# Computing the first feed-forward product beside the scans, and keeping it in device memory

## The diff under test

h1 is computed in the backward half of the scan stage (jobs 4 to 7), two units a tile, 128 units in all. A unit is 8 matmuls of one 128-feature block of W1 and one chunk of 512 tokens into the bank `pw`, one relu on ScalarE, and a store to a scratch tensor `h1_scr`. One unit follows group 1 of a tile in program order, the other follows group 3. W1 comes back from its scratch tensor a block at a time (`w1f`). In the last stage the first product is gone, W2 is held whole in SBUF (`w2q_sb`), and h1 is loaded in slots of 128x512. To make room in the scan stage, `wdt_sb` holds one direction and is loaded again after job 3's last use, and `qst` has one slot.

```diff
@@ new in the scan stage @@
+            def pump_h1(nu):
+                for _ in range(nu):
+                    q = h1s["q"]
...
+                    ft, c = q // NCH, q % NCH
+                    fpar = ft % 2
+                    if c == 0:
+                        prev_mm = h1s["mmft"].get(ft - 2)
+                        if prev_mm:
+                            b.wait("sync", sPE, prev_mm)
+                        b.wait("sync", sQs, qstate["stv"][7 * NKD + ft // 4])
+                        h1s["vld"][ft] = b.dma("sync", sW1f[fpar],
+                            w1f[:, fpar * NKD * P:(fpar + 1) * NKD * P],
+                            w1q_scr[0:NKD, :, ft * P:(ft + 1) * P]
+                            .transpose([1, 0, 2]))
+                        b.wait("tensor", sW1f[fpar], h1s["vld"][ft])
+                    pr = h1s["relu"].get(q - 1)
+                    wv = mk["wout_ev"].get(NKD - 1)
+                    tgt = max(pr or 0, wv or 0)
+                    if tgt:
+                        b.wait("tensor", sA, tgt)
+                    for k in range(NKD):
...
+                                 e.matmul(out=o, lhsT=w, rhs=r, start=st, stop=sp),
+                                 sPE if lastk else None)
+                    h1s["mmft"][ft] = v
+                    b.wait("scalar", sPE, v)
+                    pst = h1s["stv"].get(q - 2)
+                    if pst:
+                        b.wait("scalar", sH1p[q % 2], pst)
+                    h1s["relu"][q] = b.op("scalar", lambda e,
...
+                        e.activation(out=o, in_=pb[:], func=AF.Relu, bias=bc), sA)
+                    b.wait("sync", sA, h1s["relu"][q])
+                    h1s["stv"][q] = b.dma("sync", sH1p[q % 2],
+                                          h1_scr[ft][:, c * TC:(c + 1) * TC],
+                                          h1st[:, (q % 2) * TC:(q % 2 + 1) * TC])
@@ emit_B_et @@
                     if g == 1:
                         if j < 7 and et >= 1:
                             emit_A_evac_u(j + 1, et - 1)
                         pump_quant(1)
+                        if j >= 4:
+                            pump_h1(1)
@@
                     if g == 3:
                         if j < 7 and et >= 1:
                             emit_A_evac_z(j + 1, et - 1)
+                        if j >= 4:
+                            pump_h1(1)
@@ last stage: removed @@
-            for k in range(NKD):
-                b.dma("sync", sBulkH, w1q_sb[:, k * FF:(k + 1) * FF], w1q_scr[k])
...
-                for ft in range(NFT):
...
-                    for k in range(NKD):
...
-                                 w=w1q_sb[:, k * FF + ft * P:k * FF + (ft + 1) * P],
-                                 r=xn_sl(k, t0, TC), st=(k == 0), sp=last:
@@ last stage: added @@
+            for hl in range(2):
+                for fp in range(NFT // 4):
+                    fpp = hl * (NFT // 4) + fp
+                    v = b.dma("sync", sW2s[hl],
+                              w2q_sb[:, 2 * fpp * D:(2 * fpp + 2) * D],
+                              w2q_scr[2 * fpp:2 * fpp + 2].transpose([1, 0, 2]))
...
+                for ft in range(NFT):
+                    par = ft % 2
...
+                    if prev:                      # line 948's matmuls of ft - 2
+                        b.wait("gpsimd", sPE, prev)
+                    vh = b.dma("gpsimd", sH1G[par],
+                               h1sl[:, par * TC:(par + 1) * TC],
+                               h1_scr[ft][:, t0:t0 + TC])
+                    b.wait("tensor", sH1G[par], vh)
```

More of the change, by code:

```diff
@@ L108, in build_program @@
     w2q_scr = nc.dram_tensor("w2q_scr", [NFT, P, D], BF16, kind="Internal").ap()
+    h1_scr = nc.dram_tensor("h1_scr", [NFT, P, T], BF16, kind="Internal").ap()
     y_out = nc.dram_tensor("y", [T, D], F32, kind="ExternalOutput").ap()
@@ L134, in build_program @@
         sWinG = [Sem(nc, ctx, f"sWinG{i}") for i in range(2)]
+        sW1f = [Sem(nc, ctx, f"sW1f{i}") for i in range(2)]
+        sH1p = [Sem(nc, ctx, f"sH1p{i}") for i in range(2)]
+        sH1G = [Sem(nc, ctx, f"sH1G{i}") for i in range(2)]
         xn = ctx.enter_context(nc.sbuf_tensor("xn_cm", [P, NKD * T], BF16))
@@ L305, in build_program @@
             wx_sb = p12.enter_context(nc.sbuf_tensor("wx_sb", [P, 2 * NET * 96], BF16))
-            wdt_sb = p12.enter_context(nc.sbuf_tensor("wdt_sb", [RK, 2 * E], BF16))
+            wdt_sb = p12.enter_context(nc.sbuf_tensor("wdt_sb", [RK, E], BF16))
             cvec = p12.enter_context(nc.sbuf_tensor("cvec", [P, 2 * 112], F32))
@@ L328, in build_program @@
             cstage = p12.enter_context(nc.sbuf_tensor("cstage", [P, 2 * TC], BF16))
-            qst = p12.enter_context(nc.sbuf_tensor("qst", [P, 2 * TC], F32))
+            qst = p12.enter_context(nc.sbuf_tensor("qst", [P, TC], F32))
             qsg = p12.enter_context(nc.sbuf_tensor("qsg", [P, 2 * TC], BF16))
+            w1f = p12.enter_context(nc.sbuf_tensor("w1f", [P, 2 * NKD * P], BF16))
+            h1st = p12.enter_context(nc.sbuf_tensor("h1st", [P, 2 * TC], BF16))
+            b1c12 = p12.enter_context(nc.sbuf_tensor("b1c12", [P, NFT], F32))
             jobs = []
@@ L339, in build_program @@
                      [("w2", jj, q) for jj in range(NFT) for q in range(2)]
-            qstate = {"ld": 0, "cp": 0, "sign": 0, "store": 0, "vld": {}}
+            qstate = {"ld": 0, "cp": 0, "sign": 0, "store": 0, "vld": {}, "stv": {}}
             def q_src_dst(i):
@@ L357, in pump_quant @@
                         srcp, dst, thn, thp = q_src_dst(i)
-                        qsl = qst[:, (i % 2) * TC:(i % 2 + 1) * TC]
+                        qsl = qst[:, 0:TC]
                         s1 = qsg[:, 0:TC]
@@ L376, in pump_quant @@
                         qstate["store"] = b.dma("gpsimd", sQs, dst, s1)
+                        qstate["stv"][i] = qstate["store"]
                     if qstate["ld"] < len(qunits):
@@ L380, in pump_quant @@
                         srcp, dst, thn, thp = q_src_dst(i)
-                        qsl = qst[:, (i % 2) * TC:(i % 2 + 1) * TC]
-                        if i >= 2:
+                        qsl = qst[:, 0:TC]
+                        if i >= 1:
                             b.wait("gpsimd", sA, qstate["sign"])
                         qstate["vld"][i] = b.dma("gpsimd", sQl, qsl, srcp)
+            h1s = {"q": 0, "vld": {}, "mmft": {}, "relu": {}, "stv": {},
+                   "vb1": None}
+            def pump_h1(nu):
+                for _ in range(nu):
+                    q = h1s["q"]
+                    if q >= NFT * NCH:
+                        return
+                    h1s["q"] = q + 1
+                    ft, c = q // NCH, q % NCH
[16 more added lines that the diff above has]
+                    for k in range(NKD):
+                        lastk = (k == NKD - 1)
+                        v = b.op("tensor", lambda e, o=pw[:],
+                                 w=w1f[:, fpar * NKD * P + k * P:
+                                       fpar * NKD * P + (k + 1) * P],
+                                 r=xn_sl(k, c * TC, TC), st=(k == 0), sp=lastk:
+                                 e.matmul(out=o, lhsT=w, rhs=r, start=st, stop=sp),
[6 more added lines that the diff above has]
+                    h1s["relu"][q] = b.op("scalar", lambda e,
+                        o=h1st[:, (q % 2) * TC:(q % 2 + 1) * TC], pb=pw,
+                        bc=b1c12[:, ft:ft + 1]:
+                        e.activation(out=o, in_=pb[:], func=AF.Relu, bias=bc), sA)
[3 more added lines that the diff above has]
+                                          h1st[:, (q % 2) * TC:(q % 2 + 1) * TC])
@@ L427, in emit_dir_consts, with emit_wdt_load @@
                           dr[f"wx_sl_{s}"][8 * jj:8 * (jj + 1)].transpose([1, 0, 2]))
-                b.dma("gpsimd", sBulkG, wdt_sb[:, half * E:(half + 1) * E],
-                      dr[f"wdt_{s}"])
                 return v_neg, sBulkH.n, sBulkG.n
+            def emit_wdt_load(s, gate_pe):
+                if gate_pe:
+                    b.wait("gpsimd", sPE, gate_pe)
+                b.dma("gpsimd", sBulkG, wdt_sb[:], dr[f"wdt_{s}"])
+                return sBulkG.n
             def emit_wout_load(s, gate_pe):
@@ L597, in emit_delta @@
                 b.wait("tensor", sA, mk["dbc_ev"][j])
+                wl = mk.get("wdt_pend")
+                if wl is not None and j >= 4:
+                    b.wait("tensor", sBulkG, wl)
+                    mk["wdt_pend"] = None
                 prev = mk["minev"].get((j, et - 2)) or \
@@ L602, in emit_delta @@
                 mk["delta_mm"][(j, et)] = b.op("tensor", lambda e, o=pd[par][:],
-                    w=wdt_sb[:, half * E + et * P:half * E + (et + 1) * P],
+                    w=wdt_sb[:, et * P:(et + 1) * P],
                     r=dbc_sb[0:RK, 0:TC]:
@@ L766, in emit_C @@
                 b.wait("tensor", sV, mk["gate"][(j, NET - 1)])
+                hv = h1s["relu"].get(h1s["q"] - 1)
+                if hv:
```

(61 more changed lines are left out.)

## What the kernel has to compute

```python
xn = _layernorm(x)
def _mamba(x, ...):                     # once forward, once on the flipped sequence
    u, z = jnp.split(x @ win.T, 2, axis=-1)
    u = silu(depthwise_conv4(u) + bconv)
    dbc = u @ wx.T                      # dt (64), B (16), C (16)
    delta = softplus(dbc[..., :64] @ wdt.T + bdt)
    # 2048 channels x 16 states:
    h = exp(delta * A) * h + (delta * u) * B
    y = sum_n(h * C) + u * Dp
    return (y * silu(z)) @ wout.T
s = concatenate([fwd, bwd]) @ wproj.T + bproj
h1 = relu(xn @ quant(W1).T + b1)        # 4096 hidden features, weights in {-1, 0, 1}
g = silu(h1 @ quant(W2).T + b2)
y = x + s * g
```

## Baseline

| | us |
|---|---|
| median of 2 runs | 6733.99 (6716.16 to 6751.81) |
| the profiled execution, its own time | 6791.68 |
| its span in the trace (slowest core) | 6790.1 |
| VectorE busy | 4696.2 (69%) |
| TensorE busy | 2795.5 (41%) |
| ScalarE busy | 2126.5 (31%) |
| `w2slot` load of 512 KB, issue to landing | 3.6 |

### One profiled run, no edit

One profiled execution on the slowest core, in us unless ns is written; L12 is line 12 of the kernel. 1 busy time (PEld: TensorE's weight loads), 2 busy tenths in 40 slices (PEclk: granted clock), 3 DMA queues, 4 the chain that ended last, 5 costly groups with the idle time before them and its releaser, 6 DMA issues. The chain is left out here.

```text
span 6790.1 us, 35834 instructions; the slowest of 8 cores (6714.3 to 6790.1 us)
## 1 busy us (share of the span) xinstructions
PE 2795.5 (41%) x7908; PEld 926.6 (14%) x8066; DVE 4696.2 (69%) x5351; ACT 2126.5 (31%) x3486; POOL 400.8 (6%) x717
## 2 busy tenths in 40 slices
PE   2053334333433333333433343334333422259998
PEld 1010001111110011110100111001011100023333
DVE  3328886888778885888588858885888598811111
ACT  3023333333333332333333333333333333311111
POOL 0110000000000000000100000000000000000000
PEclk9965556655665656555655566556556655577878
DMA  6521111111111111111311111111111100042222
GB/s 198 138 44 44 25 23 46 24 23 23 39 33 22 23 22 50 22 24 26 68 26 22 23 46 23 26 22 48 22 23 22 45 12 11 10 109 87 87 87 69
DMA packets 107330, 294.88 MB, mean 43 GB/s; under 512 B 18032, under 2 KB 18672, under 8 KB 103024
## 3 DMA queue, kind: packets, MB, share of 16 engines
q0 software_dynamic: 80784, 225.00, 14.3%
q1 hardware_dynamic: 26336, 67.58, 3.0%
HBM read 339.74 MB, written 33.82 MB: 55 GB/s over the span
## 5 line engine op out<-in xcount | busy, mean ns | idle before, releaser
L659 ACT ACTIVATE dA_sl<-delta_sb,A_sb 128x512 bf16<-128x512 bf16 x2048 | 1309.0, 710 | 2809.1 <-DVE h_sl L711 2282.4
L726 PE MATMUL py<-h_sl,ident 128*128 128x512 bf16 x2008 | 928.5, 612 | 2905.2 <-DVE h_sl L711 2193.5
L685 DVE TENSOR_TENSOR_SCAN h_sl<-dA_sl,hcar,dBu_sb 128x512 bf16<-128x512 bf16 x1024 | 1231.6, 1264 | 27.7 <-DVE dBu_sb L674 1.4
L692 DVE TENSOR_TENSOR_SCAN h_sl<-dA_sl,hcar,dBu_sb 128x512 bf16<-128x512 bf16 x1024 | 1231.6, 1265 | 27.3 <-DVE dBu_sb L674 0.9
L674 DVE TENSOR_TENSOR dBu_sb<-du_sb,B_bc 128x2048 bf16<-128x2048 bf16 x512 | 625.1, 1221 | 327.1 <-ACT dA_sl L659 287.1
L726 PEld LDWEIGHTS py<-h_sl,ident 128*128 128x128 bf16 x2048 | 235.6, 130 | 3565.8 <-issue 3560.5
L466 PE MATMUL pdb<-xn_cm,wslot 128*128 128x512 bf16 x1001 | 437.9, 612 | 563.9 <-DMA wslot<-win_sl_b 277.3
L711 DVE TENSOR_TENSOR h_sl<-h_sl,C_bc 128x2048 bf16<-128x2048 bf16 x512 | 627.5, 1226 | 55.9 <-DVE hcar L702 4.5
L965 DVE TENSOR_TENSOR gstage<-px,b2bc 128x512 bf16<-128x512 f32 x8 | 5.2, 686 | 640.7 <-PE pw L948 640.7
L466 PE MATMUL px<-xn_cm,wslot 128*128 128x512 bf16 x1002 | 377.4, 541 | 48.9 <-DMA wslot<-win_sl_f 45.9
L780 PE MATMUL pw<-Y_sb,wout_sb 128*128 128x512 bf16 x1002 | 251.6, 405 | 95.9 <-ACT cstage L790 71.5
(11 more groups left out here) (118 smaller groups left out, 2717.0 us busy)
## 6 DMA issues: line engine op xcount, KB each, us to landing
wslot<-win_sl_f POOLq DMA_DIRECT2D x128, 256.0 KB, 4.0
wslot<-win_sl_b POOLq DMA_DIRECT2D x128, 256.0 KB, 3.7
w2slot<-w2q_scr SPq DMA_DIRECT2D x64, 512.0 KB, 3.6
xst<-x SPq DMA_DIRECT2D x32, 512.0 KB, 3.8
wstg<-w1t_sl POOLq DMA_DIRECT2D x8, 2048.0 KB, 9.7
wstg<-w2t_sl POOLq DMA_DIRECT2D x32, 512.0 KB, 3.6
B_bc<-bc_scr POOLq DMA_DIRECT2D x8, 2048.0 KB, 7.6
C_bc<-bc_scr POOLq DMA_DIRECT2D x8, 2048.0 KB, 12.4
```

Source lines behind the costliest of these rows:

```text
L659: e.activation(out=o, in_=i, func=AF.Exp, scale=sc),
L685: e.tensor_tensor_scan(out=o, data0=d0, data1=d1, initial=i, op0=ALU.mult, op1=ALU.add),
L692: e.tensor_tensor_scan(out=o[:, ::-1], data0=d0[:, ::-1], data1=d1[:, ::-1], initial=i, op0=ALU.mult, op1=ALU.add),
L726: e.matmul(out=o, lhsT=ident[:], rhs=r, start=st, stop=sp), sPE if last else None)
```

## A guess before measuring

VectorE was taken to bound the scan stage and TensorE the last stage. 6734 us plus 640 us scan loss minus 170 us last-stage gain gave 7204 us; predicted 7200 us, range 6980 to 7380 us.

## On the chip

Change in run time: +9.5%.

| | before | after |
|---|---|---|
| median, us | 6725.5 (6714.0 to 6761.2, 10 runs) | 7371.1 (7351.3 to 7382.2, 11 runs) |
| span of the profiled execution, us | 6790.1 | 7378.9 |
| last copy of the attention result out of `pw` (end of the scan stage), us | 6006.0 | 6781.1 |
| rest of the span (last stage), us | 784.1 | 597.8 |
| VectorE's waits for exponentials, us | 287.1 | 1022.4 |

The ratio of after to before is 1.0946, with a 95% interval of 1.0923 to 1.0969: slower by 9.5%, which is inside the predicted range and near its upper end. The profiled execution of before took 6791.7 us, longer than any of the ten timed ones; so the difference of the two profiled spans, 589 us, is smaller than that of the medians, 646 us.

The account below looks back on a forecast made before the run.

Parts of the forecast that it names:

- The loss of one place in the queue: Scan stage: ScalarE's lead lost twice a tile, about 7 us after group 1, 4 us after group 3; 700 us.
- The deduction of 60 us: Scan stage: 640 us taken instead of 700 us, as some of VectorE's waits for exponentials are there already.
- The gain of the last stage: Last stage: 1024 matmuls fewer save 279 us, 110 us given back for loads; about 170 us gained.
- The price of a matmul: Last stage: 1024 removed matmuls valued at 100/367 us each, 279 us.
- The waits on h1: Last stage: about 1 us for each of 64 slot pairs, plus queued attention-result loads; 110 us given back.
- The rival outcome: Scan stage keeps its length as ScalarE's lead survives; only 170 us gained, 6564 us; faster by over 2% had chance 0.07.

## Looking back

### Why the prediction was right

**The main cause.** The kernel got slower because a relu was put into ScalarE's in-order queue ahead of exponentials that VectorE needs, and that relu waits for 8 matmuls which stand on TensorE behind the state sum of the group that VectorE has just finished. With only the relu and its store moved one unit later, all other work unchanged, the kernel took 6600.1 us in place of 7371.1 us, and VectorE's waits for exponentials fell from 1022.4 to 284.8 us (287.1 before the change). The matmuls, stores and loads that the change added to the scan stage cost next to nothing by themselves: with the relu later, that stage ended at 6003.6 us, against 6006.0 us before the change. The Trainium skill, page "Perfetto Trace Analysis", section "Tensor Engine Instruction (MATMUL, LD_WEIGHTS)", says that ScalarE's and VectorE's queues are strictly first in, first out; the trace agrees for ScalarE, which stood idle for 16.79 us before a relu, though for the last 13.0 of them the exponentials behind it had their inputs and a free slot.

**The loss of one place in the queue, right.** The prediction added up four state sums, eight matmuls, a relu and four exponentials behind the end of VectorE's product with C, 7.8 us, and took off what VectorE had to do meanwhile: 7 us lost after group 1 and 4 us after group 3. The trace has 7.28 and 4.45 us, from a chain of 8.0 us.

**The deduction of 60 us, wrong.** The prediction made 640 us of 700, "as some waits for exponentials are there already". That step failed. Those waits, 287 us before, are 7 in number with up to 42.9 us each. They lie at the starts of jobs, where the copies of the out projection stand ahead of the exponentials, and they are still there with the relu moved later (284.8 us, 7 times), so the new waits come on top of them. The new ones measured 735 us, 11.5 us a tile in place of 11. A sum over a whole span was used to discount something at one place. What had to be added besides was the turn from one job to the next: there the last relu also holds back a batch of 30 silu operations and the copy `u_ext` behind them, and VectorE's waits at these turns grew from 32.1 to 72.1 us in all, with 21.4 us the longest. The scan stage lost 775 us by the traces, and 773 us by the kernel that had the new scan stage with the old last stage (7502.4 against 6729.7 us).

**The gain of the last stage, mis-sized.** The prediction valued the removed 1024 matmuls at 279 us, from a stretch in which 367 started in 100 us, and gave back 110 us for waits on h1, a gain of 170 us. Measured by the medians, the gain is 7502.4 - 7371.1 = 131 us (new scan stage with the old last stage, against the changed kernel), and the kernel with the relu later is 6729.7 - 6600.1 = 130 us below the kernel before. By the traces of the first two, the last stages took 713.6 and 597.8 us, 116 us apart; the rest of the 131 us is 5 us between the ends of their scan stages and 10 us by which the profiled executions lay off their medians. The price of a matmul was the main part that was off: the stretch came from the slowest core of one execution, at a granted clock of 0.81, and its 367 matmul records miss a few (373 weight loads started beside them). At 1.00, 16 matmuls start in 3.45 us, which makes 221 us of the 1024, an estimate without any gap between them. The waits on h1 came to 84 us and with 8 us more for the attention result (32.8 us against 25.0 us) to 92 us, near the 110 us; the wait for the first slot and the weights is another 8 us (57.9 us against 50.0 us). That leaves 121 us by this estimate. No run separates the two parts at one clock.

**The sum.** 775 - 131 = 644 us; the medians differ by 646 us. The forecast's sum of 7204 us was 167 us low: 135 us in the scan stage (775 against 640: 60 us deducted, 40 us at the turns of jobs, 35 us in the new waits) and 39 us in the last stage (131 against 170), less some 8 us because the kernel before was taken at 6734 us and measured 6725.5 us. The rival outcome, that ScalarE's lead survives and 6564 us result, is what the kernel with the relu later does: 6600.1 us. It needs the relu behind the exponentials, which the change did not have.

### What to carry to other kernels

Work that is moved into the shadow of a bottleneck must also be placed in every in-order queue that it touches: ask of its last step (here a relu of 0.69 us) what it waits for, what stands behind it in its queue, and whether what it waits for stands behind the bottleneck's newest result. If so, put that last step one or two steps later in the queue, where its input has long been ready. When a span's total of waits is used to discount a new wait, look first where those waits lie.

### What the runs showed of the hardware that had not been expected

The cores of one execution had different TensorE clocks in the last stage. In the profiled execution of the kernel before, core 6 had a granted clock of 0.81 from 6250 to 6350 us and core 4 had 1.00, which is the 2.4 GHz level, and their spans are 6790.1 and 6714.3 us. While core 6 has 367 matmul starts on record in these 100 us with TensorE busy for 97.55 us, core 4 has 408 in fewer busy microseconds, as its window shows:

```profile
6250.00:6350.00 100.00, 89.94 (x408) 38.85 (x407) 5.43 (x9) 15.21 (x23) 0.00 (x0) 1.00 0.23 74
```

The 0.81 is no average of fast and slow pieces as far as the rows go. In the timeline of TensorE on core 6, blocks of 16 matmuls start first 3.45 us and then an even 4.20 us apart, without a gap in TensorE's work:

```profile
6065.67 3.62 PE L910 MATMUL px<-xn_cm,w1q_sb 128*128 128x512 bf16 x16
6069.13 3.62 PE L910 MATMUL pd<-xn_cm,w1q_sb 128*128 128x512 bf16 x16
...
6080.89 4.37 PE L910 MATMUL px<-xn_cm,w1q_sb 128*128 128x512 bf16 x16
6085.09 4.37 PE L910 MATMUL pd<-xn_cm,w1q_sb 128*128 128x512 bf16 x15
6089.29 4.38 PE L910 MATMUL px<-xn_cm,w1q_sb 128*128 128x512 bf16 x16
```

That is 0.216 us and then 0.26 us a matmul. The Trainium skill, page "TensorE: Matmul & The Clock Gate", section "Seeing it yourself", has beside half and full a third state of the clock, a peak-current limit that takes a whole die to 13/16 of it (81.2%). The trace agrees on the figure, with 0.81, but not on the whole die, here cores 0 to 3 and cores 4 to 7: from 6130 to 6180 us the granted clocks of cores 0 to 7 were 0.81, 0.81, 1.00, 1.00, 1.00, 1.00, 0.81 and 0.81, and from 6250 to 6350 us 0.81, 0.81, 0.84, 0.84, 1.00, 1.00, 0.81 and 0.81. So neighbours went together, 6 with 7, and 4 and 5 of the same die stayed at 1.00. What set the lower clock, and why on those pairs, no run here shows. The lower clock also goes with the long profiled execution of before, which took 6791.7 us where the median of the timed ones is 6725.5 us: the spans of cores 4 and 5 are 6714.3 and 6725.5 us, those of the six others 6753.6 to 6790.1 us, and the slowest core of a stage that TensorE bounds sets the time of the whole program.
